# Sums of weight blocks in quarter pieces, six attention slots beside the last key units, and first transposes one V unit ahead

### What is the reference?

```python
# x: (4, 4096, 2048); 16 heads of 128; hidden width 5632
def attn(x):                      # attention over the 16 heads of one token
    q, k, v = (x @ W_qkv).reshape(b, s, 3, 16, 128) split on axis 2
    w = softmax(einsum('bshd,bsHd->bshH', q, k) / sqrt(128))
    return einsum('bshH,bsHd->bshd', w, v).reshape(b, s, 2048) @ W_out + b_out

def quantize(w):                  # to -1, 0, 1
    return clip(round(w / (mean(abs(w)) + 1e-8)), -1, 1)

def ffn(x):
    h = sigmoid(x @ quantize(w1).T) * (x @ quantize(w2).T)
    return h @ quantize(w3).T

x = x + layernorm(attn(layernorm(x)))
x = x + layernorm(ffn(layernorm(x)))
```

### Which lines change?

GpSimd's five sums of a pair of row blocks become 20, each over 256 columns, and those that wait for a sum count four. The six attention slots k = -6 to -1 of half 2 move behind the last six key units, one behind each, on all engines; the first of them waits for 58 key evictions instead of 64, and the three partial output rows come after them. The transposes of row tiles 3 to 7 come one V unit earlier, with two more PSUM banks in turn, and the load of the second row tile is asked for before three small constants.

```diff
+TN = {0: (0,), 1: (1,), 2: (2, 3), 3: (4,), 4: (5,), 5: (6,), 6: (7,)}
+TN.update({n: (n - 6,) for n in range(14, 22)})
...
         def sync_prog(e):
             e.dma_start(out=xs[0][:], in_=x_in[0:128, :]).then_inc(x0_ld[0], 16)
+            e.dma_start(out=xs[1][:], in_=x_in[128:256, :]).then_inc(x0_ld[1], 16)
...
-            e.dma_start(out=xs[1][:], in_=x_in[128:256, :]).then_inc(x0_ld[1], 16)
...
-                g_upto(128 + u + 3)
+                g_upto(128 + u + 3 if u < 63 else 191 + PRE)
+                if u - 64 in SC1 and SC1[u - 64] >= 2:
+                    vg_load(32 + SC1[u - 64])
             for k in range(-PRE, 64):
-                if k in SC1 and SC1[k] >= 2:
+                if k >= 0 and k in SC1:
                     vg_load(32 + SC1[k])
...
                     for i, f in enumerate((1, 2, 3, 5, 6)):
-                        e.wait_ge(p_sum, 5 * m + i + 1)
+                        e.wait_ge(p_sum, 20 * m + 4 * i + 4)
...
-                b11, b12, b21, b22 = top[:, 0:1024], top[:, 1024:2048], low[:, 0:1024], low[:, 1024:2048]
-                nc.gpsimd.tensor_tensor(bsum[0][:], b12, b22, ALU.subtract, saturate=False).then_inc(p_sum, 1)
-                nc.gpsimd.tensor_tensor(bsum[1][:], b11, b22, ALU.add, saturate=False).then_inc(p_sum, 1)
-                nc.gpsimd.tensor_tensor(bsum[2][:], b11, b12, ALU.add, saturate=False).then_inc(p_sum, 1)
-                nc.gpsimd.tensor_tensor(bsum[3][:], b21, b11, ALU.subtract, saturate=False).then_inc(p_sum, 1)
-                nc.gpsimd.tensor_tensor(bsum[4][:], b21, b22, ALU.add, saturate=False).then_inc(p_sum, 1)
+                for i, (p, po, r, ro, op) in enumerate(((top, 1024, low, 1024, ALU.subtract), (top, 0, low, 1024, ALU.add),
+                                                        (top, 0, top, 1024, ALU.add), (low, 0, top, 0, ALU.subtract),
+                                                        (low, 0, low, 1024, ALU.add))):
+                    for o in range(0, 1024, 256):
+                        nc.gpsimd.tensor_tensor(bsum[i][:, o:o + 256], p[:, po + o:po + o + 256], r[:, ro + o:ro + o + 256], op,
+                                                saturate=False).then_inc(p_sum, 1)
...
             for u, (j, h, s) in enumerate(CU):
                 attn_slot(SC0, u, 0)
                 qk_unit(1, u, j, h, s)
+                if u >= 64 - PRE:
+                    attn_slot(SC1, u - 64, 32)
...
-                    e.wait_ge(k_ev, 32 * (c + 1))
+                if b % 16 == 0:
+                    e.wait_ge(k_ev, 58 if n == 32 else 32 * (c + 1))
...
-                    if i >= 1:
-                        e.wait_ge(t1_ev, 2 * (i - 1) + q + 1)
+                    if i >= 2:
+                        e.wait_ge(t1_ev, 2 * (i - 2) + q + 1)
                     for k in range(8):
-                        op = nc.tensor.transpose(pbh[3 + q][:, 128 * k:128 * k + 128],
+                        op = nc.tensor.transpose(pbh[3 + 2 * (i % 2) + q][:, 128 * k:128 * k + 128],
...
             for n, (b, i) in enumerate(AU):
-                if n < 8:
-                    t1_transpose(n)
-                elif 14 <= n < 22:
-                    t1_transpose(n - 6)
+                for r in TN.get(n, ()):
+                    t1_transpose(r)
...
-            for k in range(-PRE, 64):
+            for k in range(3):
+                wo_rows(k, 0, 12)
+            for k in range(64):
                 attn_slot(SC1, k, 32)
-                if k < 0:
-                    if 1 - PRE <= k <= 3 - PRE:
-                        wo_rows(k + PRE - 1, 0, 12)
-                    continue
```

More of the change, by code:

```diff
@@ L660, in t1_evict @@
                     nc.scalar.activation(dst[:, 8 * q:8 * q + 8, (i % 4) * 128:(i % 4 + 1) * 128],
-                                         pbh[3 + q].rearrange("p (k t) -> p k t", k=8), AF.Copy).then_inc(t1_ev, 1)
+                                         pbh[3 + 2 * (i % 2) + q].rearrange("p (k t) -> p k t", k=8), AF.Copy).then_inc(t1_ev, 1)
             def abs_sum(q):
@@ L733, in scalar_prog @@
             for n in range(64):
-                if n < 8 or 14 <= n < 22:
-                    i = n if n < 8 else n - 6
+                for i in TN.get(n, ()):
                     t1_evict(i)
@@ L761, in scalar_prog @@
             for k in range(-PRE, 64):
-                attn_slot(SC1, k, 32)
                 if k < 0:
@@ L766, in scalar_prog @@
                     continue
+                attn_slot(SC1, k, 32)
                 if k >= 10 and k % 4 >= 2:
@@ L818, in scalar_prog @@
                         e.wait_ge(pl_st, 16 * (t - 2))
-                        e.wait_ge(p_sum, 5 * ((t - 3) // 2 + 1))
+                        e.wait_ge(p_sum, 20 * ((t - 3) // 2 + 1))
                     nc.scalar.activation(q8[t % 3][:], raw[r % 4][:], AF.Copy, bias=-MAGIC, saturate=False).then_inc(raw_fr, 1)
@@ L1065, in vector_prog @@
                     k_evict(1, u, j, h, s)
+                if u >= 64 - PRE:
+                    attn_slot(SC1, u - 64, 32)
+                    divided(32 + SC1[u - 64])
                 if u == 40:
                     gamma(0, 7)
-            for k in range(-PRE, 64):
+            for k in range(64):
                 attn_slot(SC1, k, 32)
-                if k < 0:
-                    divided(32 + SC1[k])
-                    continue
                 i = k // 4 - 1
```

### What does the profiler show before the change?

How to read it: one execution, slowest core, us unless ns; L and a number is a source line. 1 busy time by engine, 2 the same in 40 slices (tenths; PEclk the granted TensorE clock), 3 DMA queues, 4 the chain that set the end, 5 groups by cost and what they waited for, 6 DMA issues and landing times.

```text
span 2841.4 us, 39321 instructions; the slowest of 8 cores (2823.5 to 2841.4 us)
## 1 busy us (share of the span) xinstructions
PE 2645.7 (93%) x12838; PEld 1209.8 (43%) x12838; DVE 1597.5 (56%) x2163; ACT 1309.5 (46%) x2067; POOL 334.5 (12%) x212
## 2 busy tenths in 40 slices
PE   4999999998879998899999999989998999999998
PEld 2544444444334443444444443434343444444443
DVE  5400002554157768666666778887888744445564
ACT  3444442563155544566666576666666500001221
POOL 1000000000000001100000034343444300000000
PEclk9999999999989999999999999999999999999999
DMA  9778999796854432367655465656566472257664
GB/s 251 161 190 201 254 238 249 166 243 146 172 124 112 118 116 82 136 212 254 227 203 196 165 202 196 207 195 206 195 211 195 127 282 112 112 196 251 213 219 148
DMA packets 219199, 531.55 MB, mean 187 GB/s; under 512 B 50804, under 2 KB 143476, under 8 KB 184440
## 3 DMA queue, kind: packets, MB, share of 16 engines
q1 hardware_dynamic: 205464, 455.62, 49.1%
q0 software_dynamic: 13536, 73.41, 13.8%
HBM read 502.48 MB, written 85.20 MB: 207 GB/s over the span
## 4 chain that ended last, share of the span: by engine, by line
PE 69%; DVE 14%; issue 7%; DMA 5%; ACT 3%; DVEq 1%; ACTq 0%; POOL 0%; SPq 0%; POOLq 0%
PE pb L1477 25%; PE pb L1539 18%; PE pb L1372 13%; PE pb L1405 8%; PE pb L1430 4%; DVE raw L1003 2%; DVE raw L1142 2%; ACT ae L676 2%; DVE dt L1148 1%; DMA xs<-x 1%; DVE pb L928 1%; DVE hst L1216 1%; DVE sm L930 1%; DMA avg<-vscr 1%; DMA qkw<-wqk 1%
## 5 line engine op out<-in xcount | busy, mean ns | idle before, releaser
L1372 PE MATMUL pb<-XT,qkw 128*128 128x512 bf16 x2048 | 456.1, 382 | 7.4 <-DMA qkw<-wqk 7.4
L1477 PE MATMUL pb<-T2a,aform 128*128 128x512 bf16 x1408 | 340.9, 398 | 67.2 <-DVE dt L1148 66.2
L1539 PE MATMUL pb<-wf,hs 128*128 128x512 fp8e4 x1760 | 387.3, 380 | 2.7 <-DVE hs L1124 2.2
L1477 PE MATMUL pb<-T2b,aform 128*128 128x512 bf16 x1408 | 320.3, 380 | 5.9 <-DVE S1b L1033 5.9
L1372 PEld LDWEIGHTS pb<-XT,qkw 128*128 128x128 bf16 x2048 | 199.5, 99 | 242.3 <-issue 15.6
L910 DVE CAST K<-pb 128x512 bf16<-128x512 f32 x64 | 44.1, 690 | 424.0 <-PE pb L1372 424.0
L1539 PEld LDWEIGHTS pb<-wf,hs 128*128 128x128 bf16 x1760 | 172.5, 98 | 212.1 <-issue 6.0
L1477 PEld LDWEIGHTS pb<-T2a,aform 128*128 128x128 bf16 x1408 | 140.9, 101 | 256.4 <-issue 110.5
L668 ACT ACTIVATE gsl<-gsl 128x1024 f32<-128x1024 f32 x176 | 185.4, 1055 | 134.2 <-DMA gsl<-w 133.6
L1405 PE MATMUL pb<-wvb,XT 128*128 128x512 bf16 x1024 | 228.7, 385 | 14.2 <-ACT XT L660 14.2
L722 ACT ACTIVATE aform<-raw 128x1024 bf16<-128x1024 f32 x168 | 167.9, 1048 | 130.1 <-DVE raw L1003 126.9
(11 more groups left out here) (145 smaller groups left out, 3719.3 us busy)
## 6 DMA issues: line engine op xcount, KB each, us to landing
raw<-w SPq DMA_DIRECT2D x172, 1024.0 KB, 6.4
gsl<-w SPq DMA_DIRECT2D x176, 512.0 KB, 10.7
hb<-hscr SPq DMA_DIRECT2D x30, 1408.0 KB, 9.5
qkw<-wqk POOLq DMA_DIRECT2D x32, 1024.0 KB, 13.3
hscr<-hst SPq DMA_DIRECT2D x44, 512.0 KB, 3.5
wf<-w3f SPq DMA_DIRECT2D x14, 1408.0 KB, 9.1
y<-ob SPq DMA_DIRECT2D x32, 512.0 KB, 4.0
xs<-x POOLq DMA_DIRECT2D x14, 1024.0 KB, 18.3
```

The source lines that it names most:

```text
L1372: op = nc.tensor.matmul(pb[g % 3][:], qkw[jj % 3][:, k * 256 + h * 128:k * 256 + h * 128 + 128], XT[c][:, s * 8192 + k * 512:s * 8192 + k ...
L1477: op = nc.tensor.matmul(pb[b0 + bank][:], aform(s, form)[:, k * 128:k * 128 + 128], mov(k), start=(first and k == 0), stop=(k == 7), skip_ ...
L1539: op = nc.tensor.matmul(bank[:], sta(m), wf[form][:, 512 * m:512 * m + 512], start=(first and m == 0), stop=(m == NM - 1), skip_group_chec ...
```

### What were the times without the change?

| what | value |
|---|---|
| time, median of 3 runs | 2841.54 us (2840.24 to 3117.74) |
| profiled execution, its own time | 2842.9 us |
| its span, slowest core (core 4) | 2841.4 us |
| spans of all cores | 2823.5 to 2841.4 us |
| TensorE (PE) busy | 2645.7 us, 93% |
| VectorE (DVE) busy | 1597.5 us, 56% |
| ScalarE (ACT) busy | 1309.5 us, 46% |
| GpSimd (POOL) busy | 334.5 us, 12% |
| mean granted TensorE clock, core 4 | 0.973 |
| chain that ended last | PE 69%, DVE 14%, issue 7%, DMA 5%, ACT 3% |

### What was expected?

TensorE is busy 93% of the span, so only its waits and the slow clock after them can be won back. 2841.5 - 65 (sums) - 7 (start) - 3 (seam) = 2766 us, range 2744 to 2800.

### Did it help?

Change in run time: -2.8%.

| kernel | median us | range | ratio to before, 95% interval |
|---|---|---|---|
| before | 2841.28 | 2840.24 to 3117.74 | 1 |
| changed | 2760.03 | 2759.18 to 2763.63 | 0.9718 [0.9699, 0.9737] |

A forecast was written before the change was run, and what follows sets the result against it.

The forecast's parts named there:

- The wait for the running GpSimd instruction: Sums stage: VectorE instructions on SBUF operands wait for the running GpSimd instruction; four lose 5.6 us, with quarters about 1.8.
- The clock term: Sums stage: TensorE's product after a long wait takes 6.08 instead of 3.62 us; 2.4 us to win in each of eleven.
- 65: Sums stage: us forecast as gained from shorter waits and faster products, counted from 76 since some clock loss may stay.
- the two small terms: Forecast gains outside the sums stage: 7 us at the kernel's start and 3 us at the seam.
- The start: Kernel's beginning: transposes one V unit ahead remove about five XT eviction waits, 9 us; x loads give some back: 7 us.
- The seam: Six attention slots, 778 to 805 us, moved beside key units; the wait for wout's end replaces most gain: 3 us.
- The 20 us forecast for the load: Last of wout, asked for after the last key unit: 4 MB at 215 GB/s take some 20 us.
- The way it could have ended slower: Sums stage: if fixed cost makes a piece 1.3 us, 20 pieces exceed two units' 28 us; about 60 us more, 2900.

### Why was the prediction right?

**The main cause.** Of the 81 us that the change took off, some 71 come from one thing: VectorE no longer waits for long GpSimd instructions in the stage where GpSimd sums blocks of the quantised w3, and so TensorE waits less for VectorE. That stage took 939.4 us before and 868.9 us after, and with the quartered sums as the only change the kernel went from 2842.1 to 2769.5 us (ratio 0.9745, 95% interval 0.9729 to 0.9761).

**The wait for the running GpSimd instruction was right, with its size.** The prediction read it from one clip of VectorE that ended 1.1 us after the GpSimd instruction beside it. Four lengths of GpSimd instruction now bear it out: about 2.0 us for the shortest of the whole sums, and medians of 1.10 for halves, 0.64 for quarters and 0.2 with nearly no work; the clip in the burst takes 3.02, 2.11, 1.66 and 1.22 us. The prediction put a quarter at 0.6 us and the loss of four VectorE instructions at 1.8 instead of 5.6 us; in one burst they lose 0.48, 0.43, 0.44 and 0.44 us, 1.8 together. TensorE's wait behind them, for dt (the combined products that VectorE has to write before the next unit), fell from 5.07 to 1.22 us, the 3.8 us of the sum.

The Trainium skill, "SBUF — State Buffer", section "Who interferes with whom", says that the two engines share a port pair as an exclusive lock for a whole instruction, and that on VectorE's side only instructions in a two-port mode or with two SBUF inputs take it. By that rule the product from PSUM should be free and the one from SBUF not; the trace agrees, 0.68 us against 1.11 to 1.16 us in the same burst.

**The clock term was mis-sized, 26 for 21 us.** The prediction took eleven long waits, each 3.8 us shorter and followed by a product 2.4 us faster at the full clock, and eleven short waits of 0.7 us gone, 76 us in all; it counted 65, as some of the loss to the low clock might stay. None stayed: behind the shortened waits the product takes 3.61 us, and the granted clock of the stage went from 0.96 to 1.00. But there was less to win than the one product of 6.08 us had shown: before the change the eleven products took 4.90 to 6.43 us, together 21.2 us more than at 3.61 us each, and TensorE's busy time on these products fell by 21.1 us (340.9 to 319.8). The waits themselves came out as forecast: from 1600 us on those for dt fell from 61.3 to 12.6 us, 48.7 less where 49.5 were forecast. Busy time and waits together are 69.8 us, close to the 70.6 us of the stage. With the sums in halves the two come apart: on the slowest core the wait was 2.62 us and the product behind it already took 3.61 us, and that kernel took 2787.4 and 2791.9 us.

**Why 65 came out well.** There is luck in it: the 11 us held back, for a loss that did not stay, covered some 5 us of a loss that had not been there. On core 4 the 65 us were 6 too few against 70.6; the two small terms were 3.5 too many, 3.4 us appeared where none were forecast, between 1154 and 1379 us, and 1.1 us were lost in the last stage. The whole missed by 6 us (2766 against 2760.0): 4.4 by these terms, and the rest lies between the profiled spans and the medians.

**The start was mis-sized, 7 for 4.9 us.** Five waits for ScalarE's eviction of XT, the turned row tiles, were to go, worth 9 us, less something for the loads of x. The waits went (14.2 to 3.9 us), but loads took back nearly half instead of a quarter: VectorE waits 3.98 us for the ninth row tile before it normalises the eighth, and TensorE 3.40 us after it; TensorE also waits 2.3 us for a part of V's weights, as it did not before. With the earlier transposes and the earlier load alone the kernel's ratio was 0.9982 [0.9973, 0.9992].

**The seam was right in kind; its 3 us do not show.** The prediction said that the wait for the last part of wout would replace most of the gain of putting six attention slots beside the last key units; TensorE waits 8.3 us for it in the changed kernel. On core 4 the time from the first query products to 1154 us is 1.6 us shorter, but over the eight cores the time from the first query product to the first with w1 has a median of 824.4 us before and 824.8 after, and with the slots moved alone the ratio was 0.9995 [0.9984, 1.0005]. Without that load, using the third quarter's rows again, this median is 813.2 us and the whole kernel took 2755.2 us, 5 to 8 us less; a wait of 7.0 us for ScalarE stayed. The 20 us forecast for the load are near the 18 us from its issue (777.56 us) to the product that waited for it (795.52), but not by their working: the profile counts the load as four of 512 KB, 2 MB and not 4, which at 215 GB/s is some 10 us. What stretched it to 18 was not tried.

**The way it could have ended slower did not come.** It needed pieces of 1.3 us; they took 0.64. GpSimd's busy time in the stage rose from 267 to 321 us, waits included, in some 640 us, and nothing that the profile shows waits for its end.

**Left open.** The 3.4 us between 1154 and 1379 us. TensorE's waits for dt there and just before fell from 3.4 to 0.5 us, and ScalarE's for raw weights from 47.8 to 33.6 us; GpSimd runs no sums there. With the quartered sums alone the same stretch was 1.6 us shorter (227.4 against 229.0). It is not shown that the change moves it: from the first product with w1 to the first with w3 the cores of the kernel before differ by up to 4 us in its profiled execution, and core 4 is the longest of them. Over the eight cores the median of that time went from 1173.4 to 1102.0 us, 71.4 less.

### What carries over to other kernels?

Where a fast engine's instruction takes longer in some stretches than in others, look at what its neighbour runs at that moment: if the end of one follows the end of the other, the length of a single instruction of the neighbour is the price, and cutting it into pieces pays even though the neighbour then does more work in all. Count what the pause does to TensorE's clock as well as the pause, over all its occurrences and not from one: here one product gave 2.4 us, and the mean of eleven was 1.9. Work moved off a gap is worth only what the next load leaves of it: ask which transfer is released by the same event, and how long after the event it lands.

### What was not expected of the hardware?

- A GpSimd sum of two fp8 operands costs about 0.18 us plus 0.46 us for each 256 columns: 0.195, 0.638 and 1.100 us were the medians for 8, 256 and 512 columns, and about 2.0 us for 1024 where no VectorE instruction came between.
- A VectorE clip in the burst loses less than the piece beside it: 0.44 us with pieces of 0.64, 0.89 with 1.10 and 1.80 with 2.0 us, about 0.2 us less each time.
- How long a wait was did not settle whether TensorE's clock fell behind it. In the kernel before, waits of 5.06 to 5.44 us left products of 4.90 to 6.56 us, on every core (3.61 us at the full clock), and a wait of 2.1 us one of 5.30 us on cores 4 and 5 (granted clock 0.68 on core 4) but of 3.61 on the six others. With halves, behind 2.6 us all but a few took 3.61 us, and behind the one wait of 3.0 us that each core has, four cores took 3.61 us and four 5.30 to 6.50. Most of the matmuls of the 6.08 us product started 0.43 us apart, the pace of 512 columns at the 1.2 GHz level.
